# A third PSUM bank for the expert outputs, and centering in the bank of the sums, logits and transposes

## The diff under test

`y` gets three PSUM banks in place of two; the product of slot s goes to bank s % 3 and waits for the weighting of slot s - 3. The bank `cen` is gone: from the third pair on centering writes `misc`, and `misc_free` covers it. The schedule is laid out anew with a lead of 108 slots, so that users of `misc` in the running pairs stand two slots apart or more.

```diff
-LEAD = 106
+LEAD = 108
+YBUF = 3
...
-            at["center1", r, k] = t0 + 13 + 2 * k
-            at["norm1", r, k] = t0 + 41 + 2 * k
-            at["add1", r, k] = t0 + 58 + 2 * k
-            at["square2", r, k] = t0 + (54 + k if k < 4 else 56 + k)
-            at["norm2", r, k] = t0 + 81 + k
-        for name, when in (("total", 54), ("hidden", 55), ("out", 56), ("gate", 57)):
+            at["center1", r, k] = t0 + (14 + 2 * k if k < 4 else 16 + 2 * k)
+            at["norm1", r, k] = t0 + 42 + 2 * k
+            at["add1", r, k] = t0 + 62 + 2 * k
+            at["square2", r, k] = t0 + (56 + k if k < 4 else 59 + k)
+            at["norm2", r, k] = t0 + 83 + k
+
+        for name, when in (("total", 55), ("hidden", 58), ("out", 60), ("gate", 61)):
             at[name, r, 0] = t0 + when
-        for name, when in (("var1", (20, 26)), ("vstore1", (21, 27)), ("vload1", (24, 29)), ("pow1a", (29, 31)),
-                           ("pow1b", (30, 32)), ("rstore1", (33, 35)), ("repeat1", (34, 36)),
-                           ("var2", (59, 63)), ("vstore2", (60, 64)), ("vload2", (63, 67)), ("combine", (70, 74)),
-                           ("pow2a", (71, 75)), ("pow2b", (72, 76)), ("rstore2", (74, 78)), ("repeat2", (75, 79)),
-                           ("logits", (85, 90)), ("turn_l", (86, 91)), ("weights", (95, 105)), ("turn_w", (97, 107)),
-                           ("wstore", (98, 108))):
+        for name, when in (("var1", (22, 30)), ("vstore1", (23, 31)), ("vload1", (26, 34)), ("pow1a", (31, 39)),
+                           ("pow1b", (32, 40)), ("rstore1", (35, 42)), ("repeat1", (36, 43)),
+                           ("var2", (62, 66)), ("vstore2", (63, 67)), ("vload2", (66, 70)), ("combine", (73, 77)),
+                           ("pow2a", (74, 78)), ("pow2b", (75, 79)), ("rstore2", (77, 81)), ("repeat2", (78, 82)),
+                           ("logits", (88, 94)), ("turn_l", (90, 96)), ("weights", (99, 111)), ("turn_w", (100, 112)),
+                           ("wstore", (101, 113))):
...
-            at[f"route{n}", r, 0] = t0 + 87 + n
-            at[f"route{n}", r, 1] = t0 + 96 + n
+            at[f"route{n}", r, 0] = t0 + 91 + n
+            at[f"route{n}", r, 1] = t0 + 103 + n
...
-            at[name, r, i] += SECOND_LATER
+            sooner = name in ("logits", "turn_l") or i == 0 and (name in ("weights", "turn_w", "wstore")
+                                                                 or name.startswith("route"))
+            at[name, r, i] += 4 if sooner else 8 if name in ("turn_w", "wstore") else 6
+    at["var2", 1, 1], at["vstore2", 1, 1] = 21, 22
...
-        y = ctx.enter_context(nc.psum_tensor("y", [128, 2, 512], fp32))
-        cen = ctx.enter_context(nc.psum_tensor("cen", [128, 512], fp32))
+        y = ctx.enter_context(nc.psum_tensor("y", [128, YBUF, 512], fp32))
...
             def misc_free(m):
                 for back in range(m - 1, FIRST - 1, -1):
+                    for r, k in due(back, "center1"):
+                        if r > 1:
+                            return pe.wait_ge(sq1_ready, nth(r, k))
...
-            def cen_free(r, k):
-                if (r, k) == (2, 0):
-                    return pe.wait_ge(w_spread, SPREAD)
-                pe.wait_ge(xc_ready, nth(r, k) - 1)
-                pe.wait_ge(sq1_ready, nth(r, k) - 1)
...
                     if r > 1:
-                        cen_free(r, k)
+                        misc_free(m)
...
-                        if s > 1:
-                            pe.wait_ge(wy_ready, s - 1)
-                        elif s == 0:
+                        if s == 0:
                             pe.wait_ge(xs_ready, CH)
                             pe.wait_ge(lg_ready, 2)
+                        elif s == 2:
+                            pe.wait_ge(w_spread, SPREAD)
+                        elif s >= YBUF:
+                            pe.wait_ge(wy_ready, s - YBUF + 1)
                         pe.wait_ge(gelu_done, s + 1)
                         for i in range(IMG):
-                            last = nc.tensor.matmul(y[i * C:(i + 1) * C, s % 2, 0:N], w2[:, e, :], g[:, s % GBUF, i, :],
+                            last = nc.tensor.matmul(y[i * C:(i + 1) * C, s % YBUF, 0:N], w2[:, e, :], g[:, s % GBUF, i, :],
                                                     start=True, stop=True)
```

More of the change, by code:

```diff
@@ L48 @@
 SPREAD = 4
-SECOND_LATER = 6
 def groups(r):
@@ L108, in schedule @@
                         ("spread2", (-82,)), ("norm2", (-81, -79, -79, -76, -74, -68, -68)),
-                        ("logits", (-80, -76, 6)), ("turn_l", (-78, 0, 7)),
-                        ("turn_ahead", (-73,)), ("weights", (-69, 3, 16)), ("turn_w", (1, 4, 18)),
-                        ("spread_w", (1, 1, 5, 5)), ("wstore", (1, 4, 18)), ("repeat", (2, 5, 6, 18, 20)),
[1 row of a table removed]
+                        ("logits", (-80, -76, 6)), ("turn_l", (-78, 0, 8)),
+                        ("turn_ahead", (-73,)), ("weights", (-69, 3, 16)), ("turn_w", (1, 4, 17)),
+                        ("spread_w", (1, 1, 5, 5)), ("wstore", (1, 4, 17)), ("repeat", (2, 5, 6, 18, 20)),
[1 row of a table added]
                         ("route3", (-74, 1, 11)), ("route4", (-73, 2, 12)), ("route5", (-72, 2, 13)),
@@ L314, in early_bank @@
         def early_bank(k):
-            return z[:, k // 2, k % 2, 0:N] if k < 4 else y[:, k - 4, 0:N] if k < 6 else cen[:, 0:N]
+            return z[:, k // 2, k % 2, 0:N] if k < 4 else y[:, k - 4, 0:N]
         def center1_bank(r, k):
-            return early_bank(k) if r == 0 else early_bank((6, 5, 4, 0, 1, 2, 3)[k]) if r == 1 else cen[:, 0:N]
+            return early_bank(k) if r == 0 else early_bank((6, 5, 4, 0, 1, 2, 3)[k]) if r == 1 else misc[:, 0:N]
         def square_of(k):
@@ L336, in spread_w_bank @@
         def spread_w_bank(e):
-            return cen if e % 2 else misc
+            return y[:, 2, :] if e % 2 else misc[:]
         block = ctx.enter_context(nc.Block())
@@ L581, in slot @@
                             act.wait_ge(rows2_psum, 3)
-                            nc.scalar.activation(u_row, cen[:, 0:HALF], ACT.Square).then_inc(mean_squared, 1)
+                            nc.scalar.activation(u_row, y[:, 2, 0:HALF], ACT.Square).then_inc(mean_squared, 1)
                         nc.scalar.activation(wy[:, k, :], xs[:, 0, k, :], ACT.Copy, scale=gate[:, 0:1]
@@ L740, in slot @@
                     dve.wait_ge(y_ready, s + 1)
-                    nc.vector.scalar_tensor_tensor(out=wy[:, e, :], in0=y[:, e % 2, 0:N], scalar=b2t[:, e:e + 1],
+                    nc.vector.scalar_tensor_tensor(out=wy[:, e, :], in0=y[:, s % YBUF, 0:N], scalar=b2t[:, e:e + 1],
                                                    in1=wb[:, j % WBUF, e, :], op0=ALU.add, op1=ALU.mult
@@ L945, in misc_free @@
                     for _, e in due(back, "spread_w"):
-                        return pe.wait_ge(w_spread, e + 1 if spread_w_bank(e) is misc else e)
-            def cen_free(r, k):
-                if (r, k) == (2, 0):
-                    return pe.wait_ge(w_spread, SPREAD)
-                pe.wait_ge(xc_ready, nth(r, k) - 1)
-                pe.wait_ge(sq1_ready, nth(r, k) - 1)
+                        return pe.wait_ge(w_spread, e + 1 if e % 2 == 0 else e)
             def rows_of(k, h):
@@ L1020, in slot @@
                     sum_rows(misc[:, HALF:2 * HALF], sel_c, square_of).then_inc(rows2_psum, 1)
-                    sum_rows(cen[:, 0:HALF], sel_d, lambda k: xs[:, 0, k, :]).then_inc(rows2_psum, 1)
+                    sum_rows(y[:, 2, 0:HALF], sel_d, lambda k: xs[:, 0, k, :]).then_inc(rows2_psum, 1)
                 for r, q in due(m, "var1"):
```

## The computation

```python
x = x + conv(ln_channels(x))          # conv(v) = v * sigmoid(relu(total(v) @ w1.T) @ w2.T)
t = tokens(x)                         # (16, 3136, 64)
n = ln_tokens(t)
probs = softmax(n @ gate_w + gate_b)  # 8 experts
cw = probs where among the top two, else 0
acc = 0
for e in range(8):
    h = gelu(n @ W1[e] + b1[e])       # 64 -> 128
    acc += cw[:, e] * (h @ W2[e] + b2[e])
x = from_tokens(t + acc)
```

## Where the time went without the edit

| | |
|---|---|
| time, median of 3 runs | 997.92 us (991.99 to 998.75) |
| the profiled execution's own time | 992.83 us |
| its span | 990.7 us |
| TensorE (PE) busy | 910.3 us, 92% |
| VectorE (DVE) busy | 646.5 us, 65% |
| ScalarE (ACT) busy | 552.3 us, 56% |
| GpSimd (POOL) busy | 453.7 us, 46% |
| y products, L1142 | 396.8 us busy, 12.7 us idle before them |
| z products, L1000 | 402.8 us busy, 2.5 us idle before them |
| centering products of all pairs, L1128 | 42.7 us busy |

### One profiled run, no edit

The page is one execution under the profiler, slowest core; times in us unless marked ns, Lnnn a source line. Parts: engine busy times, 40 slices in busy tenths (PEclk is TensorE's granted clock), DMA queues, the critical chain, the costliest instruction groups (busy, mean ns, idle before and its releaser), DMA issues.

```text
span 990.7 us, 14612 instructions
## 1 busy us (share of the span) xinstructions
PE 910.3 (92%) x4644; PEld 318.9 (32%) x4644; DVE 646.5 (65%) x1237; ACT 552.3 (56%) x736; POOL 453.7 (46%) x411
## 2 busy tenths in 40 slices
PE   7678996879999899989999999998998899999997
PEld 3333332323333333323332333333332233333332
DVE  5458644856478665786559764686647966776565
ACT  4445663546645566556655566556664555555553
POOL 0432476226572286523783256632756229432322
PEclk9879997989999999999999999999999999999999
DMA  6048776298767777596786887667775967758640
GB/s 167 3 114 208 156 167 157 75 215 199 162 154 167 188 178 170 127 216 164 166 180 141 191 201 156 151 149 188 180 166 132 200 140 160 159 135 201 156 113 19
DMA packets 52929, 155.21 MB, mean 157 GB/s; under 512 B 25712, under 2 KB 41592, under 8 KB 45944
## 3 DMA queue, kind: packets, MB, share of 16 engines
q1 hardware_dynamic: 52856, 154.31, 67.9%
HBM read 138.78 MB, written 15.50 MB: 156 GB/s over the span
## 4 chain that ended last, share of the span: by engine, by line
PE 44%; POOL 19%; issue 17%; DVE 13%; DMA 4%; ACT 1%; POOLq 0%; SPq 0%; DVEq 0%; ACTq 0%
PE y L1142 18%; PE z L1000 18%; POOL r L525 5%; DVE wy L741 5%; POOL wy L557 5%; POOL xs L551 4%; POOL r L499 3%; DMA vt<-v_rows 3%; DVE x L822 3%; DMA wb<-w_rows 1%; DVE xs L883 1%; PE misc L1036 1%; PE z L1128 1%; PE misc L1039 1%; PE misc L1074 1%
## 5 line engine op out<-in xcount | busy, mean ns | idle before, releaser
L575 ACT ACTIVATE g<-z,b1t 128x896 f32<-128x896 f32 x448 | 432.7, 1004 | 322.2 <-PE z L1000 321.9
L741 DVE SCALAR_TENSOR_TENSOR wy<-y,b2t,wb 128x448 f32<-128x448 f32 x448 | 303.1, 679 | 287.3 <-PE y L1142 282.2
L1142 PE MATMUL y<-g,w 128*64 128x448 f32 x1792 | 396.8, 558 | 12.7 <-DVE wy L741 12.4
L1000 PE MATMUL z<-xs,w1c 64*128 64x448 f32 x1792 | 402.8, 568 | 2.5 <-ACT g L575 2.5
L557 POOL TENSOR_TENSOR wy<-wy 128x448 f32<-128x448 f32 x168 | 212.0, 1265 | 391.2 <-DVE wy L741 390.2
L1000 PEld LDWEIGHTS z<-xs,w1c 64*128 64x128 f32 x1792 | 155.5, 187 | 245.5 <-issue 181.9
L822 DVE TENSOR_TENSOR x<-x,wy 128x448 f32<-128x448 f32 x280 | 179.4, 641 | 18.1 <-POOL wy L557 17.9
L1142 PEld LDWEIGHTS y<-g,w 128*64 128x64 f32 x1792 | 110.5, 137 | 247.8 <-issue 159.9
L499 POOL TENSOR_TENSOR r<-vt,neg_half 128x14 f32<-128x14 f32 (+2 forms) x28 | 66.3, 2372 | 30.4 <-DMA vt<-v_rows 30.4
L525 POOL TENSOR_TENSOR r<-vt,neg_half 128x14 f32<-128x14 f32 (+2 forms) x28 | 71.0, 2536 | 1.1
L551 POOL TENSOR_TENSOR xs<-x,rb 128x448 f32<-128x448 f32 x49 | 55.6, 1144 | 5.1 <-DMA rb<-r_rows 5.1
(11 more groups left out here) (140 smaller groups left out, 382.5 us busy)
## 6 DMA issues: line engine op xcount, KB each, us to landing
wb<-w_rows SPq DMA_DIRECT2D x108, 896.0 KB, 10.4
x<-in_x_dram SPq DMA_DIRECT2D x56, 224.0 KB, 4.8
rb<-r_rows SPq DMA_DIRECT2D x28, 448.0 KB, 5.3
out_dram<-x SPq DMA_DIRECT2D x56, 224.0 KB, 7.9
rb<-r_rows SPq DMA_DIRECT2D x28, 336.0 KB, 5.2
wb<-w_rows SPq DMA_DIRECT2D x12, 224.0 KB, 4.3
v_rows<-vr SPq DMA_DIRECT2D x56, 7.0 KB
v_rows<-vr SPq DMA_DIRECT2D x56, 5.2 KB
```

Source lines behind the costliest of these rows:

```text
L575: nc.scalar.activation(g[:, m % GBUF, :, :], z[:, m % 2, :, 0:N], ACT.Gelu, bias=b1t[:, e:e + 1]).then_inc(gelu_done, 1)
L741: nc.vector.scalar_tensor_tensor(out=wy[:, e, :], in0=y[:, e % 2, 0:N], scalar=b2t[:, e:e + 1], in1=wb[:, j % WBUF, e, :], op0=ALU.add, op ...
L1000: last = nc.tensor.matmul(z[:, s % 2, i, 0:N], w1c[part, e, :], xs[part, r % XBUF, k, :], start=True, stop=True)
L1142: last = nc.tensor.matmul(y[i * C:(i + 1) * C, s % 2, 0:N], w2[:, e, :], g[:, s % GBUF, i, :], start=True, stop=True)
```

## Expected

TensorE was taken to bound the kernel from 230 to 830 us; 25.0 us of its waits there and 5.7 us earlier made 997.9 - 30.7 = 967.2, the clock perhaps one or two more: 966 us, range 953 to 985.

## Timing with the edit

The kernel now needs 3.7% less time.

The changed kernel took 958.51 us (median of 4 runs, 954.16 to 962.14) against 995.36 us for the kernel before (4 runs beside them): 36.9 us less, a ratio of 0.963 with a 95% interval of 0.957 to 0.969. The profiled execution took 954.16 us.

A forecast was written before the change was run, and what follows sets the result against it.

The forecast's parts named there:

- That TensorE bounds the kernel and only its idle time can be won: From 230 to 830 us TensorE was said to set the time, with only some 6 us idle in 120 to win.
- The y products' 9.8 us: From 230 to 830 us, y products wait 9.8 us for VectorE to empty a bank; a third bank should remove all.
- The hidden product's 8.5 and 5.7 us: Waits one slot behind the sum it reads, 8.5 us from 230 to 830 us, 5.7 earlier; three slots remove them.
- The transposes' 3.2 us: From 230 to 830 us, the logits' transposes wait 3.2 us one slot behind the copy they read; two slots were given.
- The logits' 3.5 us: From 230 to 830 us, the logits wait 3.5 us for the last normalized chunk; they get one slot more.
- The logits' 7.8 us in the first pair's stretch: This wait was to stay, since there the logits come one slot sooner against the normalization.
- One or two us from the clock: From 110 to 230 us TensorE's clock stands at 0.93; a steadier stream may give back one or two us.
- That centering in the shared bank costs nothing: Centering shares the bank of sums and transposes; two slots apart, some 4 us, should hide its wait for the previous copy.

## Looking back

### Why the prediction was right, and where its steps missed

**The main cause.** The kernel became 36.9 us faster because the new order of slots takes work for the next pair out of places where TensorE had to wait for it; the third y bank has almost no part in it. With the new order and two y banks the kernel took 960.05 us, 35.2 us less than before; with the three banks and the old order 987.54 us, 7.7 us less. In the order the largest piece that was singled out is where the gate's hidden product stands against VectorE's sums of experts. In the new order, with the total one slot behind the last norm product and the hidden product one slot behind the total, as in the kernel before, the kernel took 954.86 us in one place and 978.12 us with all three one slot sooner, which is their old place among the sums; there the hidden product waits 23.3 us. GpSimd's load counts too: in the kernel before, with just two of the four powers of the first norm moved six slots later, to eight slots behind the other two (and the store and load behind them), the kernel took 977.45 us, 19.0 us less. More than half of that, 9.0 of 15.3 us between the profiled executions, lies in the first pair, where the changed kernel gained only 2.1; in pairs 2 to 5 the powers gave 6.7 us of the 27 that the changed kernel gained. The pieces are not a sum: each run changes the clock too, and the waits pass from one place to the next. The other moves of the new order were not tried one by one.

**That TensorE bounds the kernel and only its idle time can be won** was right. It is busy 119.43 of 120 us in the middle now, and the idle time over the span fell by 27.0 us.

**The y products' 9.8 us, to be removed by the third bank,** was the term most mis-sized. In the new order two banks still make y wait 10.0 us between 230 and 830 us, and the third removes that wait; but 5.4 us come back as waits of the z products for ScalarE and 2.9 us at the transposes of the weights for GpSimd. Both hang on VectorE: in the same stretch ScalarE's tanh of the routing waits 12.1 us for it, and GpSimd's weights 36.1 us. The longest wait of z, 3.05 us at 823.92 us, stands behind a wait of 3.98 us of that tanh at 822.56 us. VectorE's longest stretches without a gap of 0.15 us, in which it routes, normalizes and sums at once, are not shorter for one bank more: 37.2 to 40.7 us per pair with two banks, 40.7 to 41.7 us with three. The third bank was worth 1.5 us here, within the uncertainty; in the old order, together with the shared centering bank, 7.7 us.

**The hidden product's 8.5 and 5.7 us, to be removed by three slots of distance,** did go (0.1 us is left in the whole kernel), but the reason was wrong. With the total one slot ahead of it again, the kernel took 953.45 us and the hidden product waited 1.6 us in all; with the last norm product two slots ahead as well, as in the old order, 954.86 us and 4.3 us. Not the number of slots counts but what VectorE has in its queue between the last y product and the total: in the old place a weighting, a sum, a norm product, a weighting, a sum and the total, 3.9 us behind a cover of 1.7 us of z products. One slot later only a weighting stands between the last norm product and the total, and the total itself took 0.16 us instead of 0.90; the hidden product then waited 0.33 us in a pair of the steady stretch. (The 5.7 us stop, at 207 us, belongs to the second pair and not to the first, which ends at 193.6 us.)

**The transposes' 3.2 us** went as forecast: a wait of 0.6 us is left in the whole span. This term rests on the lists of waits alone; no run undid it by itself. The 4.3 us that TensorE idled ahead of the second norm's sums of squares (var2) between 230 and 830 us are gone too and were not in the sum.

**The logits' 3.5 us, to be removed by one slot more,** went. But with only GpSimd's two powers moved, in the kernel before, they went as well, so the slot was not needed for that.

**The logits' 7.8 us in the first pair's stretch, which were to stay,** fell to 4.1. The step looked only at the slots of the logits and of the products they need, and missed that the diff also spreads GpSimd's powers. With those powers alone moved, in the kernel before, this wait fell to 1.9 us.

**One or two us from the clock** was too little for the two profiled executions: TensorE's busy time is 11.3 us shorter for the same instructions. From 150 to 170 us the granted clock was 0.74 before, in a stretch that holds a stop of 7.79 us, and is 0.91 now. But the clock also differs between executions of one kernel: the changed one ran at 0.985, 0.975, 0.977 and 0.981, in 954.16, 962.14, 960.10 and 956.93 us. At 0.975 it took 962.14 us, and the profiled execution before, also at 0.975, 992.83 us: 30.7 us apart. That this is the forecast's sum is luck, since the terms are others. The Trainium skill, in "TensorE: Matmul & The Clock Gate", section "Why this matters for your kernels", asks to avoid long idle gaps between bursts of matmuls because the clock falls after them; the trace agrees, with 0.74 in the 20 us that hold the 7.79 us stop.

**That centering in the shared bank costs nothing** was right for the new order: 0.0 us idle ahead of it. It hangs on the order. With the old one, where the first norm's sums of squares (var1) stand one slot beside it in the same bank, the centering products waited 4.2 us between 230 and 830 us for the copy of var1.

The sum, 966 us with a range of 953 to 985, held 958.51 us because the terms that were too large (y, 8.3 us given back at z and the transposes) and those too small or left out (the logits, var2, the clock) nearly met. That is luck: the sum counts the hidden product's distance in slots, and its place among VectorE's sums, which decides some 20 us, is not in it.

### What to carry to other kernels

When several engines work through lists of slots, the distance of a product to its source in slots says little; read from the timeline what the source's engine has queued between its last input and that source, and whether the consumer has work to cover it. Before buying a buffer for a wait, ask which engine is late and look where the lateness would show next: a bank more took away 10.0 us of waiting at y, and 8.3 us came back at z and at the transposes of the weights. Where one engine holds rare long steps (here powers of 2 to 3 us), keep them out of the slots in which it also feeds others.

The Trainium skill, in "Perfetto Trace Analysis", section "Matmul Optimizations", advises to use all eight PSUM banks. Here all eight were in use before and after, the eighth for centering or for y, and the times are 36.9 us apart; in the new order with seven in steady use, two of them for y, the kernel was 1.5 us above the changed one, within the uncertainty.

### What the runs showed of the hardware

A VectorE product of 128x1 took 0.90 us where a GpSimd sum ran beside it, and 0.16 us where none did: its median is 900 ns in the kernel before, with GpSimd's sum from 440.19 to 441.63 us and the product's end at 441.65, and 160 ns in the changed kernel. The same step again took 0.90 us in the run that put the hidden product back to the old place, and ended at 435.01, by the end of GpSimd's sum at 434.99. The Trainium skill, in "SBUF — State Buffer", section "Who interferes with whom", says that a VectorE instruction with two SBUF inputs contends with a GpSimd instruction that reads SBUF, and that the order of issue decides which one is held up; the ends of these rows agree with it. So does a third case: with the total alone moved two slots later, the product began at 423.38 us, late in a GpSimd sum that ended at 423.68, took 0.32 us and ended at 423.70. No run here took GpSimd's sum away to test it alone, so of the 1.7 us that the hidden product waited per pair, the some 0.7 us of this are argued and not shown.

With the hidden product back at its old place, the clock fell behind four of the five stops of 2.7 us and not behind the first: the 14 us from 436, 552, 666 and 783 us on have a mean granted clock of 0.81, 0.81, 0.88 and 0.89, those from 323 on 1.00. Behind the five stops of 1.7 us of the kernel before, the 14 us from 326, 442, 558, 676 and 793 us on were all at 1.00, the higher of the two levels (2.4 GHz); the eight y products behind the one at 441.79 us took their usual 1.72 us.
